# Window attention of a two-layer model: four images to a pass of the engines' loop

## The edit

The loop in `images` takes four images per pass in place of two: 15 passes in place of 30, for the same images 2 to 61. The set of buffers is still the image's parity. Nothing else differs; every engine of this stage goes through it.

```diff
             one(0, 0)
             one(1, 1)
-            with eng.Fori(1, B // 2 - 1) as i:
-                for u in range(2):
-                    one(2 * i + u, u)
+            with eng.Fori(0, (B - 4) // 4) as i:
+                for u in range(4):
+                    one(4 * i + 2 + u, u % 2)
             one(B - 2, 0)
             one(B - 1, 1)
```

## What the kernel has to compute

```python
starts = np.arange(0, L - W_WIN + 1, HOP)          # W_WIN = 20, HOP = 10, L = 324
segs = x[:, idx].reshape(B * S, W_WIN, C)
normed = _layernorm(segs, ln_g, ln_b)
segs_out = normed + _mha(normed, w_in, b_in, w_out, b_out)
...
out = jnp.zeros_like(x).at[:, flat_idx].add(vals)
return out / jnp.clip(cnt, 1.0)[..., None] + x
```

## The kernel as it stood

| | |
|---|---|
| median of 3 runs | 4739.81 us (4737.41 to 4746.02) |
| the profiled execution: time, span | 4729.94 us, 4728.2 us |
| TensorE matmuls, whole span | 3129.6 us busy (66%), 51577 instructions |
| VectorE, ScalarE, GpSimd, whole span | 2299.5, 1481.0, 1722.5 us busy |
| TensorE, 2072 to 2482 us (in the loop) | 330.02 us busy of 410, granted clock 0.73 |
| VectorE, ScalarE, GpSimd, the same stretch | 155.77, 133.19, 109.00 us busy |
| instruction queue, 2400 to 2800 us | 102 packets, 1.67 MB; no other queue moved data |

### Profiler output for the unedited kernel

The page is one execution under the profiler, slowest core; times in us unless marked ns, Lnnn a source line. Parts: engine busy times, 40 slices in busy tenths (PEclk is TensorE's granted clock), DMA queues, the critical chain, the costliest instruction groups (busy, mean ns, idle before and its releaser), DMA issues. The chain is left out here.

```text
span 4728.2 us, 132690 instructions
## 1 busy us (share of the span) xinstructions
PE 3129.6 (66%) x51577; PEld 2513.4 (53%) x51577; DVE 2299.5 (49%) x5549; ACT 1481.0 (31%) x3576; POOL 1722.5 (36%) x1636
## 2 busy tenths in 40 slices
PE   8699999970079907877877878876413236555554
PEld 8577777760079904555555555555412135444443
DVE  3466666666444475433333333336447899511110
ACT  0255555530034405333333333336100036311111
POOL 0244444404756501222222222220000035588887
PEclk9799999985589955777677776778855566678887
DMA  9400000002122242000000000003540000133333
GB/s 302 170 0 0 0 0 0 0 1 73 53 65 72 67 118 68 4 4 4 4 4 4 4 4 4 4 4 92 165 61 0 0 0 0 28 61 58 58 58 46
DMA packets 228282, 196.40 MB, mean 42 GB/s; under 512 B 70352, under 2 KB 197840, under 8 KB 226480
## 3 DMA queue, kind: packets, MB, share of 16 engines
q1 hardware_dynamic: 154192, 128.84, 9.4%
q0 software_dynamic: 50752, 46.50, 4.9%
q10 hardware_dynamic: 22944, 14.81, 1.1%
HBM read 110.33 MB, written 79.67 MB: 40 GB/s over the span
## 5 line engine op out<-in xcount | busy, mean ns | idle before, releaser
L1300 POOL TENSOR_TENSOR at_pr<-at_pr,at_inv 128x640 f32<-128x640 f32 x128 | 162.4, 1269 | 886.0 <-DVE at_inv L1519 886.0
L1437 ACT ACTIVATE at_pt<-at_bank 128x160 f32<-128x160 f32 x512 | 156.5, 306 | 931.4 <-PE at_bank L1359 931.4
L1359 PE MATMUL at_bank<-at_wv,at_xw 128*128 128x128 f32 x1024 | 334.4, 420 | 45.1 <-DVE wide_turned_rows L1527 44.3
L2173 PE MATMUL ffn_up<-ffn_xt,ffn_wu 128*128 128x324 f32 (+1 forms) x384 | 191.7, 659 | 240.2 <-DVE ffn_xt L2231 192.7
L2142 POOL DMA_INDIRECT out_dram<-ffn_y,ffn_at x192 | 304.7, 1587 | 63.6 <-issue 58.1
L2241 DVE TENSOR_TENSOR ffn_y<-ffn_yps,ffn_x 108x384 f32<-108x384 f32 x64 | 35.7, 557 | 527.4 <-DMA out_dram<-ffn_y,ffn_at 513.2
L1345 PE MATMUL at_bank<-at_kx,at_qm 32*32 32x30 f32 x16384 | 213.8, 202 | 109.5 <-issue 107.3
L1365 PE MATMUL at_bank<-at_pt,at_vb 32*32 32x40 f32 x16384 | 226.1, 240 | 72.8 <-issue 72.5
L1345 PEld LDWEIGHTS at_bank<-at_kx,at_qm 32*32 32x32 f32 x16384 | 183.2, 115 | 143.6 <-issue 119.4
L1365 PEld LDWEIGHTS at_bank<-at_pt,at_vb 32*32 32x32 f32 x16384 | 142.8, 120 | 213.4 <-issue 212.7
L2208 ACT ACTIVATE ffn_hid<-ffn_up,ffn_wu 128x324 f32<-128x324 f32 (+1 forms) x192 | 101.1, 529 | 490.3 <-PE ffn_up L2173 489.8
(11 more groups left out here) (286 smaller groups left out, 8213.3 us busy)
## 6 DMA issues: line engine op xcount, KB each, us to landing
tok_x<-in_patches_dram SPq DMA_DIRECT2D x98, 384.0 KB, 3.8
sorted_rows<-wide_turned_rows SPq DMA_DIRECT2D x11, 1056.0 KB, 14.3
ffn_x<-sorted_rows SPq DMA_DIRECT2D x88, 132.0 KB, 2.1
add_y<-token_out SPq DMA_DIRECT2D x18, 576.0 KB, 4.2
h_keep<-front_h SPq DMA_DIRECT2D x6, 1728.0 KB, 15.1
out_dram<-back_h ACTq DMA_DIRECT2D x6, 1728.0 KB, 16.0
expert_rows<-lg_xn SPq DMA_DIRECT2D x54, 192.0 KB, 2.1
ffn_wd<-in_ffn_wd_dram SPq DMA_DIRECT2D x32, 192.0 KB, 3.0
```

Source lines behind the costliest of these rows:

```text
L1300: pool.tensor_tensor(part, part, inv[:, :, j0:j0 + SB].unsqueeze(3).broadcast_to([P, 2, SB, WIN]), ALU.mult).then_inc(weighted, 1)
L1359: pe.matmul(V[n % 2], xw[u][:, GW * n:GW * (n + 1), :], wv[:, :], start=True, stop=True).then_inc(turned, 1)
L1437: act.activation(pt[n % GW][:, :, :, :].rearrange("p h a q -> p a h q"), PT[n % 2][:, :, :, 0:HOP], ACT.Copy).then_inc(turned_in, 1)
L2173: pe.matmul(up[c_ % 2][0:M, m, 0:N], wu[v % 2][:, m * P:m * P + M], xt[c_ % 2][:, :], start=True, stop=True).then_inc(upped, 1)
```

## On the chip

Faster: a run takes 1.1% less time than it did.

With four images per pass the kernel takes 4689.57 us (median of 4 runs, 4680.87 to 4695.05) against 4740.94 us before (median of 4 runs, one more than in the table ahead): ratio 0.9890, 95% interval 0.9875 to 0.9905, that is 51 us less. The two profiled executions lie 44 us apart (spans 4728.2 and 4684.3 us).

A forecast was written before the change was run, and what follows sets the result against it. TensorE, running into the instruction fetch, was taken to bound the window attention. Between savings of 20 us (visible stops) and 31 us (whole images) it took 26 us, expecting 4714 us, range 4698 to 4734 us.

The forecast's parts named there:

- TensorE sets the pace: Window attention, 1866 to 3240 us: TensorE is busy mostly, its idle time nearly all waits for instructions; 15 jumps go.
- By the gap alone: Head of the window attention loop: 15 jumps fewer, each priced by its visible TensorE stop, 15 x 38.5/29 = 20 us saved.
- By whole images: Window attention, projection to projection: images behind a jump take 2.08 us longer on average, 15 x 2.08 = 31 us saved.
- Between the two sums I take 26 us.: Window attention loop: the saving taken is 26 us, between 20 us from visible stops and 31 us from image times.
- The fetch stops inside an image stay: Inside each window attention image: instruction stops remain, at other places, as the longer body is fetched at the same rate.
- The other side: Third and fourth image of a pass each get one more 1.33 us stop: 40 us lost against 26, 4754 us; slower 0.06.

## Afterwards

### Why the prediction had the cause right and the size too small

The main cause, shown: TensorE jumps back 15 times less, and in this kernel each jump taken out of the loop was worth about 2.7 us (40.0 us of loop for 15 jumps in the traces; 28.9 us more for the next ten, with twelve images per pass). TensorE's loop alone over four images gave 4689.92 us, the full change's 4689.57; the other three engines' loops alone gave 4730.61 us, a ratio of 0.9991 (0.9981 to 1.0002) to before.

**TensorE sets the pace, its body is fetched again on every pass, and the jump is a stop.** Right: the stops of the first transpose behind a jump fell from 29 to 14. That nearly all of TensorE's idle time waits for no other engine was read too broadly: before, it also waited 44.3 us in 61 stops for VectorE, about one an image, beside 215 us in the three largest rows of stops for instructions.

**By the gap alone, 15 stops of 1.33 us, 20 us.** This sum took the visible stop at the loop's head as the whole price. It is too small, and the stops themselves gave less than that: on the matmul side they fell by only 13.8 us (38.5 to 24.7 us), since the 14 that are left are 1.76 us long. The gap is not the price. Before, an image with a jump took 23.07 us and one without 20.66; of the 2.41 us between them 1.24 are idle time of TensorE and 1.17 are matmuls and weight loads that ran longer, at a granted clock of 0.71 against 0.77. Two images in a row show it, the second with the jump, in the windows view of before:

```profile
2429.70:2449.60 19.90, 16.57 (x553) 12.06 (x553) 8.48 (x15) 7.11 (x23) 5.83 (x6) 0.76 0.02 4
2449.60:2473.17 23.57, 19.05 (x554) 13.13 (x553) 8.48 (x15) 7.11 (x23) 5.68 (x6) 0.64 0.02 4
```

The matmuls of the two images are the same, and those of the second are busy 2.48 us longer.

**By whole images, 15 times 2.08 us, 31 us.** This was the right kind of sum, from two images of each kind. Over 28 images with a jump and 29 without, the difference is 2.41 us, and 15 times that is 36 us of the loop's 40. The rest is two shifts that go against each other: the images without a jump went from 20.66 to 20.43 us on average, which over images 4 to 60 is 13 us, and the jumps that are left cost 2.93 us in place of 2.41, which is 7 us back. Neither was traced to a cause.

**"Between the two sums I take 26 us."** This is the step that failed: it prices a jump at 1.7 us (26 over 15), and the loop gave 2.7 (40.0 over 15). The gap's sum is a part of the whole images' sum, not a second estimate of the same thing, so the middle between the two had no ground. The whole-image sum was the one to keep, and the range should have reached well below it: 4698 us at its low end against 4689.57 measured. Had it kept 31 us, the forecast would still have been short of 40. The 51 us between the medians are more than the 44 us between the profiled executions; with a second set of runs of before, 4731.74 us, the same median after (TensorE's loop alone) is 42 us less. How much of the 51 is the spread of before is not settled.

**The fetch stops inside an image stay, at other places.** Right in sum: 104.0 and 100.1 us in the scores, 72.5 and 69.8 us while attending.

**The other side, that the added images meet one more stop each and the kernel gets slower, 4754 us.** Didn't happen: the three images without a jump in a pass took 20.43 us on average, no more than before.

**What the prediction didn't see: the price of a jump moves with the place of the loop's code.** TensorE's stops for instructions lie 256 of its instructions apart. From the head of the loop to the first such boundary there are 115. With 80 instructions of TensorE put ahead of the loop, and still two images per pass, 35 are left; the kernel took 4804.88 us, and a jump (again images with one against images without) cost 4.63 us in place of 2.41. There the first stretch is used up while the next one is still on its way: after 17 matmuls TensorE stood a second time behind each of 28 jumps, 2.22 us on average, and in one such stop the granted clock went from 1.00 ahead of it to 0.50 behind it. Most of the loss is matmuls that ran longer, not idle time: images with a jump took 2.36 us more than before, 2.04 of them with TensorE busy on the same matmuls, at a clock of 0.62 in place of 0.71.

With 128 put ahead, 243 are left; the kernel took 4682.47 us, as little as the change, with all its jumps, and a jump cost 0.99 us in place of 2.41. The second stop does not explain this one, since before it stood behind only 8 of 28 jumps, 0.25 us each. Images with a jump took 1.47 us less than before, 0.90 of them with TensorE busy, at a clock of 0.77 in place of 0.71. This code is also fetched with one packet less per pass (340 packets in place of 368), and the stops inside an image lie elsewhere. Which of the three makes the jump cheaper, the room at the head, the packet or the other stops, was not separated.

The change left the head where it was, so its gain is in the main that of fewer jumps at the price that they have there. With the head moved, the change would be worth less: with the 128 instructions ahead in both, four images per pass gave a ratio of 0.9869 to before and two gave 0.9904, 17 us apart.

**Open.** How a jump's price divides into idle time and slower matmuls differs between traces of equal loops (with TensorE alone over four images, 0.64 us of the 3.08 are idle; with the full change, 1.69 of the 2.93). Images without a jump differ by their place in the pass as well: with the change, the second to fourth took 20.74, 21.02 and 19.52 us, so a price taken from their mean holds only to some tenths of a microsecond.

### What to carry to other kernels

Where an engine's loop body is fetched again on every pass, price a jump by the difference between whole iterations with and without one, over all of them, and not by the stop at the head. Before crediting an unrolled loop, move the loop's head by some instructions and measure again: here 80 of them cost 75 us and 128 gained 49 us, about as much as halving the number of jumps. Find the engine that pays first; unrolling the other three brought no gain clear of the spread.

### What the runs showed of the hardware

The stops of TensorE inside an image lie 256 of its instructions apart, or a multiple of that. In the timeline of before, between two stops:

```profile
2439.53 0.32 PE L1365 MATMUL at_bank<-at_pt,at_vb 32*32 32x40 f32 x18 [1.12 <-issue]
2439.78 0.60 PE L1359 MATMUL at_bank<-at_wv,at_xw 128*128 128x128 f32 x2
2440.31 1.70 PE L1345 MATMUL at_bank<-at_kx,at_qm 32*32 32x30 f32 x108
2443.01 0.53 PE L1345 MATMUL at_bank<-at_kx,at_qm 32*32 32x30 f32 x20 [0.99 <-issue]
```

18, 2 and 108 are 128 matmuls, each with its weight load: 256 instructions, used up in 3.5 us. The instruction queue's packets are 16.4 KB (1.67 MB in 102). The Trainium skill says the same on the page "Runtime: NRT & Kernel Launch", section "Instruction fetch mechanics": the fetch goes in blocks of 16 KiB, 256 instructions, and a taken branch to a target that isn't held waits for its block. This trace agrees, with 1.33 us a jump at the head before. The same section of the Trainium skill also calls the crossing of a block boundary "mostly hidden". Here it is not, where small matmuls use a block up in 3.5 us: the score matmuls waited 104.0 us in 75 stops before. That moving the loop within its blocks, by 80 or by 128 instructions, moves the whole kernel by 1.6% one way and 1.0% the other was not expected.

The jumps taken out also saved fetches: 38 packets for the first 15 jumps, 16 for the next ten. But packets alone don't set the time: with 80 instructions put ahead of the loop the kernel fetched 369 of them, one more than before, and took 4804.88 us.
